# Expert results scattered to token order, second matrix and biases read through registers, first matrix copied by ScalarE in the second layer

## The diff under test

The token's place in the result (twice its number, plus one where the expert is its second choice) travels with each scattered row in two more columns. In the expert stage VectorE works out the target addresses from them, and GpSimd scatters each slot's results to a DRAM tensor in token order; that tensor is read back with one plain load for each batch. The gathers, their indices and the arithmetic for them (`result_rows`) are gone. TensorE, ScalarE and VectorE each load the slot's expert into a register and read the second matrix and the biases in place. The first matrix is still copied to a fixed tile: by VectorE in layer 0, by ScalarE in layer 1. The row buffers of the expert stage go from 4 to 8.

```diff
 def collect_load(sp, R, W, b, buf=0, bufs=1):
     sp.dma_start(R.kept[buf][:, :, :], W.kept[b].rearrange("(t p) c -> p t c", p=P)).then_inc(R.kept_loaded[buf], 16)
+    sp.dma_start(R.got[buf][:, :, :, :], W.token_out[bass.ds(b * (TOP * T), TOP * T), :]
+                 .rearrange("(t p j) c -> p t j c", p=P, j=TOP)).then_inc(R.got_loaded[buf], 16)
...
 def experts_tensor(pe, nc, R, X, W):
...
             pe.wait_ge(X.w1_ready, c + 2)
-            pe.wait_ge(X.turned_ready, c + 2)
+            if R.layer == 1:
+                pe.wait_ge(X.turned_ready, c + 2)
...
         if is_slot(R, s - 1):
-            pe.wait_ge(X.tail_ready[i], X.before // 2 + i4 * 2 + (k - 1) // 2 + 1)
+            e = expert_of(pe, R, s - 1)
             pe.wait_ge(X.hidden_ready, c)
...
                 last = mm(W.m_ps[:, i, 0:C], X.hidden[:, (k - 1) % 4, f * P:(f + 1) * P],
-                          X.tile_tail[:, (k - 1) % 4, f * C:(f + 1) * C],
+                          X.tail[:, bass.ds(e, 1), f * C:(f + 1) * C].rearrange("p a f -> p (a f)"),
                           start=(f == 0), stop=(f == R.chunks - 1))
...
 def experts_scalar(act, nc, R, X, W):
...
         if is_slot(R, s + 1):
-            act.wait_ge(X.tail_ready[(k + 1) % 2], X.before // 2 + i4 * 2 + (k + 1) // 2 + 1)
+            e = expert(s + 1, k + 1)
             act.wait_ge(X.up_full, c + 2)
...
-                                            bias=X.tile_tail[:, (k + 1) % 4, R.chunks * C + f:R.chunks * C + f + 1])
+                                            bias=X.tail[:, bass.ds(e, 1), R.chunks * C + f])
             last.then_inc(X.hidden_ready, 1)
-        if is_slot(R, s + 2) and k % 2 == 1:
...
-            nc.scalar.activation(X.tile_tail[:, (k + 2) % 4, :], X.tail[:, bass.ds(e, 1), :]
-                                 .rearrange("p a f -> p (a f)"), ACT.Copy).then_inc(X.tail_ready[k % 2], 1)
-        if is_slot(R, s - 2):
-            act.wait_ge(X.out_ready, c - 1)
-            act.dma_start(W.sorted_out[bass.ds((s - 2) * P, P), :], X.out[:, (k - 2) % 4, :]
-                          ).then_inc(X.out_written[(k - 2) % 4], 16)
+        if is_slot(R, s + 2) and R.layer == 1:
+            e = expert(s + 2, k + 2)
+            if begun(c + 1):
+                act.wait_ge(X.up_full, c + 1)
+            nc.scalar.activation(X.tile_w1[:, (k + 2) % 2, :], X.w1[:, bass.ds(e, 1), :].rearrange("p a f -> p (a f)"),
+                                 ACT.Copy).then_inc(X.w1_ready, 1)
...
 def experts_vector(dve, nc, R, X, W):
...
             v.tensor_copy(X.rows_t[:, i, :], turned[i][:, 0:P]).then_inc(X.turned_ready, 1)
-            if k % 2 == 0:
...
+            if R.layer == 0:
+                e = expert(s + 2, k + 2)
+                v.tensor_copy(X.tile_w1[:, i, :], X.w1[:, bass.ds(e, 1), :].rearrange("p a f -> p (a f)")).then_inc(X.w1_ready, 1)
...
+            v.scalar_tensor_tensor(X.ids[:, b:b + 1], X.rows[:, (k - 1) % 8, C + 1:C + 2], W.numbers[:, bass.ds(e, 1)],
+                                   X.rows[:, (k - 1) % 8, C:C + 1], ALU.not_equal, ALU.add)
+            v.tensor_tensor(X.out[:, b, :], W.m_ps[:, (k - 1) % 2, 0:C],
+                            X.tail[:, bass.ds(e, 1), R.chunks * (C + 1):].rearrange("p a f -> p (a f)"),
+                            ALU.add).then_inc(X.out_ready, 1)
...
 def experts_gpsimd(pool, nc, R, X, W):
...
-            nc.gpsimd.tensor_copy(X.tile_w1[:, (k + 2) % 2, :], X.w1[:, bass.ds(e, 1), :]
-                                  .rearrange("p a f -> p (a f)")).then_inc(X.w1_ready, 1)
+        if is_slot(R, s - 1):
+            b = (k - 1) % 4
+            pool.wait_ge(X.out_ready, c)
+            pool.indirect_dma_start(W.token_out, bass.IndirectOffsetOnAxis(ap=X.ids[:, b:b + 1], axis=0),
+                                    X.out[:, b, :], None).then_inc(X.out_written[b], 16)
...
-def gather(pool, nc, R, W, b, turn, k, buf=0, bufs=1):
...
-    pool.indirect_dma_start(R.got[buf][:, t, j, :], None, W.sorted_out[0:R.slots * P, :],
-                            bass.IndirectOffsetOnAxis(ap=R.got_row[:, turn, t, j:j + 1], axis=0)
-                            ).then_inc(R.gathered[buf], 16)
...
-def result_rows(dve, nc, R, W):
```

More of the change, by code:

```diff
@@ L550, in body @@
         for slot in range(SLOTS):
-            if slot == 0 and has(n + 3) and layer == 1:
-                collect_index(dve, nc, Q, n + 3, turn)
             groups = schedule[slot] if has(n + 1) else []
@@ L698, in body @@
                 scatter(pool, nc, R, W, n - 3, cur, slot - 8)
-            if 1 <= slot <= 8 and has(n + 3) and layer == 1:
-                gather(pool, nc, Q, W, n + 3, turn, slot - 1)
             if slot == 13 and has(n + 3) and layer == 1:
@@ L754, in body @@
         if has(n - 2):
-            b, src = n - 2, R.total[:, :, :] if layer == 0 else R.rows[:, nxt, :, :]
+            b, src = n - 2, R.total[:, :, :] if layer == 0 else R.rows[:, nxt, :, 0:C]
             if layer == 1:
@@ L807 @@
 MAX_E = 14
+ROW = C + 2
 class Routing:
@@ L838, in __init__ @@
             "seen new rank hot_rank row_f row".split())
[L839 to L842, removed]
+        (self.got_stats, self.got_mean_var, self.got_rstd) = (bufs[name] for name in
+            "got_stats got_mean_var got_rstd".split())
+        (self.tiles, self.tiles_i, self.marks, self.table_f, self.table) = (bufs[name] for name in
+            "tiles tiles_i marks table_f table".split())
         (self.pad_row, self.passed, self.table_step, self.counts_full, self.tiles_ready,
@@ L847, in __init__ @@
             "marks_ready table_full table_ready pad_ready".split())
-        self.row_all, self.weight = (sb(name, [P, TILES, TOP]) for name in ("row_all", "weight"))
+        self.weight = sb("weight", [P, TILES, TOP])
         (self.place_step, self.choice_step, self.var, self.rstd_ready, self.eps_added, self.step, self.rows_ready) = (sem(name) for name in
@@ L866, in __init__ @@
                 "nt_ready mix_full sum_ready".split())
-        self.gathered = [ctx.enter_context(nc.semaphore(f"r{layer}_gathered{i}")) for i in range(layer + 1)]
+        self.got_loaded = [ctx.enter_context(nc.semaphore(f"r{layer}_got_loaded{i}")) for i in range(layer + 1)]
         self.kept_loaded = [ctx.enter_context(nc.semaphore(f"r{layer}_kept_loaded{i}")) for i in range(layer + 1)]
@@ L886, in routing_buffers @@
         got=[shared[:, 0:2 * TT, :].rearrange("p (t j) c -> p t j c", j=TOP)], kept=[shared[:, 2 * TT:3 * TT, :]],
-        rows=sb("rows", [P, NB, TT, C]), turned=sb("turned", [P, T]),
+        rows=sb("rows", [P, NB, TT, ROW]), turned=sb("turned", [P, T]),
         square_sum=sb("square_sum", [P, 2, TT]), rstd=sb("rstd", [P, 3, TT]),
@@ L945, in x_norm @@
         for t in range(TT):
-            out = R.rows[:, turn, t, :] if R.layer == 1 else R.normed[:, t, :]
+            out = R.rows[:, turn, t, 0:C] if R.layer == 1 else R.normed[:, t, :]
             last = nc.vector.tensor_scalar(out, A.x[:, b * TT + t, :], A.minus_mean[:, bass.ds(b * TT + t, 1)],
@@ L1042, in place @@
             dve.wait_ge(R.scattered, MOVES * b)
+        v.tensor_copy(R.rows[:, turn, :, C], W.token[:, bass.ds(b * TT, TT)])
+        v.tensor_copy(R.rows[:, turn, :, C + 1], R.best_f[:, :, 0])
         v.tensor_copy(R.row[:, turn, :, :], R.row_f[:, :, :]).then_inc(R.row_ready, 1)
-        v.tensor_copy(R.row_all[:, bass.ds(b * TT, TT), :], R.row_f[:, :, :]).then_inc(R.place_step, 1)
+        v.tensor_reduce(R.new[:, 0:E], R.chosen[:, :, 0:E].rearrange("p t e -> p e t"), AX.X, ALU.add).then_inc(R.place_step, 1)
         dve.wait_ge(R.place_step, step + 3)
-        v.tensor_reduce(R.new[:, 0:E], R.chosen[:, :, 0:E].rearrange("p t e -> p e t"), AX.X, ALU.add).then_inc(R.place_step, 1)
-        dve.wait_ge(R.place_step, step + 4)
         v.tensor_tensor(R.seen[:, 0:E], R.seen[:, 0:E], R.new[:, 0:E], ALU.add).then_inc(R.seen_ready, 1)
@@ L1098, in route_gpsimd_rows @@
     pool.wait_ge(R.rstd_ready, 2 * b + 2)
-    nc.gpsimd.tensor_tensor(R.rows[:, turn, :, :], R.total[:, :, :], spread(R.rstd[:, 2, :], 2, [P, TT, C]),
+    nc.gpsimd.tensor_tensor(R.rows[:, turn, :, 0:C], R.total[:, :, :], spread(R.rstd[:, 2, :], 2, [P, TT, C]),
                             ALU.mult).then_inc(R.rows_ready, 1)
@@ L1122, in route_turn_rows @@
     for t in range(TT):
-        last = nc.tensor.transpose(W.misc[:, t * P:(t + 1) * P], R.rows[:, turn, t, :], W.ident[:, :])
+        last = nc.tensor.transpose(W.misc[:, t * P:(t + 1) * P], R.rows[:, turn, t, 0:C], W.ident[:, :])
     last.then_inc(R.ft_full, 1)
@@ L1292, in __init__ @@
         self.tile_w1 = sb("tile_w1", [P, 2, F])
-        self.tile_tail = sb("tile_tail", [P, 4, R.chunks * C + R.chunks + C])
-        self.rows = sb("rows", [P, 4, C])
+        self.rows = sb("rows", [P, 8, ROW])
+        self.ids = sb("ids", [P, 4], U32)
         self.rows_t = sb("rows_t", [P, 2, P])
@@ L1315, in tile_events, with tile_sweep @@
     events["rows_loaded"] = [sem(f"rows_loaded{i}") for i in range(4)]
```

(97 more changed lines are left out.)

83 lines of the change are left out of this document (31 added, 52 removed).

## The program it belongs to

```python
logits = x @ gate_w.T
probs = jax.nn.softmax(logits, axis=-1)
top2_p, top2_i = jax.lax.top_k(probs, 2)
w = top2_p / jnp.maximum(top2_p.sum(-1, keepdims=True), 1e-10)
hh = jnp.einsum('nd,edf->nef', x, w1) + b1
hh = jax.nn.gelu(hh, approximate=False)
all_out = jnp.einsum('nef,efd->ned', hh, w2) + b2
out0 = all_out[n, top2_i[:, 0]]
out1 = all_out[n, top2_i[:, 1]]
moe_out = w[:, 0:1] * out0 + w[:, 1:2] * out1
result = jnp.clip(x + moe_out, -100.0, 100.0)
```

## The kernel as it stood

| what | value |
|---|---|
| time, median of 3 runs (lowest to highest) | 2729.49 us (2726.81 to 2734.53) |
| profiled execution, its own time | 2734.48 us |
| profiled execution, its span | 2732.7 us |
| TensorE (PE) busy | 2058.7 us, 75% of the span |
| VectorE (DVE) busy | 1719.0 us, 63% |
| ScalarE (ACT) busy | 1409.8 us, 52% |
| GpSimd (POOL) busy | 1128.9 us, 41% |

### Profiler output for the unedited kernel

One profiled execution on the slowest core, in us unless ns is written; L12 is line 12 of the kernel. 1 busy time (PEld: TensorE's weight loads), 2 busy tenths in 40 slices (PEclk: granted clock), 3 DMA queues, 4 the chain that ended last, 5 costly groups with the idle time before them and its releaser, 6 DMA issues.

```text
span 2732.7 us, 64218 instructions
## 1 busy us (share of the span) xinstructions
PE 2058.7 (75%) x17604; PEld 1336.3 (49%) x17788; DVE 1719.0 (63%) x5052; ACT 1409.8 (52%) x3258; POOL 1128.9 (41%) x1397
## 2 busy tenths in 40 slices
PE   1899999898999947999179988888888882788000
PEld 0355455444555547999135544544455541677000
DVE  3777777777777524343478877877777754444444
ACT  0366666565666615777126655556555661566000
POOL 1112444343433354333533345445454325322776
PEclk9899999999999958999579999999999995899555
DMA  5232234222332032222334333433334303233222
GB/s 147 62 100 66 68 97 104 71 68 80 91 100 69 26 101 61 69 69 66 92 87 116 87 88 107 115 84 91 83 102 111 80 25 109 84 96 94 85 85 80
DMA packets 232254, 233.42 MB, mean 85 GB/s; under 512 B 31324, under 2 KB 211996, under 8 KB 223740
## 3 DMA queue, kind: packets, MB, share of 16 engines
q1 hardware_dynamic: 172608, 176.42, 24.3%
q0 software_dynamic: 17088, 35.03, 4.7%
q10 hardware_dynamic: 42300, 18.78, 2.4%
HBM read 127.76 MB, written 103.42 MB: 85 GB/s over the span
## 4 chain that ended last, share of the span: by engine, by line
PE 43%; DVE 19%; issue 13%; POOL 9%; ACT 6%; DMA 4%; ACTq 3%; SPq 1%; DVEq 1%; another core or an unknown queue 0%; POOLq 0%
PE o_ps L196 7%; DVE neg_max L493 6%; PE m_ps L218 5%; PE s_ps L1363 5%; PE m_ps L1373 5%; PE s_ps L180 5%; POOL last_got_sb L1213 4%; PE m_ps L213 4%; PE s_ps L178 3%; DMA k_stack<-stack_dram 3%; PE misc L238 2%; ACT probs L377 2%; ACTq L1410 1%; PE misc L297 1%; ACT x_hidden L1395 1%
## 5 line engine op out<-in xcount | busy, mean ns | idle before, releaser
L493 DVE TENSOR_REDUCE neg_max<-m_ps 128x1 f32<-128x384 f32 (+3 forms) x1408 | 861.9, 638 | 336.3 <-PE m_ps L218 283.3
L377 ACT ACTIVATE probs<-s_ps 128x1024 f32<-128x1024 f32 (+3 forms) x1024 | 693.5, 702 | 435.5 <-PE s_ps L180 411.6
L218 PE MATMUL m_ps<-k_stack,q_stack 128*128 128x128 bf16 (+3 forms) x1984 | 496.7, 307 | 0.0
L213 PE MATMUL m_ps<-causal_sb,ident_sb 128*128 128x128 bf16 (+2 forms) x1408 | 356.9, 253 | 173.1 <-DVE neg_max L493 106.8
L180 PE MATMUL s_ps<-q_stack,k_stack 128*128 128x384 bf16 (+3 forms) x1928 | 477.4, 299 | 0.0
L178 PE MATMUL s_ps<-ident_sb,causal_sb 128*128 128x128 bf16 x2048 | 412.9, 222 | 36.0 <-ACT probs L377 18.5
L196 PE MATMUL o_ps<-probs,v_aug 128*32 128x512 f32 (+3 forms) x4096 | 382.9, 446 | 0.6
L1200 POOL DMA_INDIRECT sorted_in<-route_rows,route_row x256 | 255.6, 998 | 174.3 <-DVE route_row L1043 107.0
L1395 ACT ACTIVATE x_hidden<-s_ps,x_tile_tail 128x128 f32<-128x128 f32 x828 | 243.7, 367 | 103.0 <-PE s_ps L1363 63.3
L213 PEld LDWEIGHTS m_ps<-causal_sb,ident_sb 128*128 128x128 bf16 x1408 | 138.8, 99 | 318.2 <-DVE neg_max L493 239.0
L1459 POOL COPY x_tile_w<-x_w 128x512 f32 (+1 forms) x278 | 151.1, 544 | 307.6 <-PE s_ps L1363 307.6
(11 more groups left out here) (205 smaller groups left out, 2829.0 us busy)
## 6 DMA issues: line engine op xcount, KB each, us to landing
q_stack<-stack_dram SPq DMA_DIRECT2D x64, 512.0 KB, 7.4
k_stack<-stack_dram SPq DMA_DIRECT2D x64, 512.0 KB, 9.1
stack_dram<-part SPq DMA_DIRECT2D x64, 384.0 KB
x_rows<-sorted_in SPq DMA_DIRECT2D x278, 64.0 KB, 1.8
sorted_out<-x_out ACTq DMA_DIRECT2D x278, 64.0 KB, 1.6
stack_dram<-part SPq DMA_DIRECT2D x64, 256.0 KB
stack_dram<-part SPq DMA_DIRECT2D x64, 128.0 KB
kept_dram<-route_shared SPq DMA_DIRECT2D x16, 256.0 KB, 2.3
```

Source lines behind the costliest of these rows:

```text
L213: mm(bank[:, :, keys - P:keys], W.ident16[:, :], W.causal[:, :].unsqueeze(1).to_broadcast([P, heads, P]), start=True, stop=False, skip_gro ...
L218: last = mm(bank[:, h - h0, :], A.q_stack[:, nxt, pair, qt * P:(qt + 1) * P], A.k_stack[:, nxt, half, pair, 0:keys], start=False, stop=(h ...
L377: do(A.probs[:, g % 4, :, 0:T - kt * P], W.s_ps[:, 2 * (g % 2):2 * (g % 2) + 2, 0:T - kt * P], ACT.Exp, scale=SCALE).then_inc(A.probs_read ...
L493: v.tensor_reduce(A.neg_max[:, ph, qt, h0:h0 + heads], W.m_ps[:, g % 2, 0:heads * (qt + 1) * P].rearrange("p (h k) -> p h k", h=heads), AX ...
```

## Expected

TensorE bounds the first expert stage, the ScalarE loop the second, VectorE the last stage after the change. Terms -70 - 20 + 110 + 20 = +40 us give 2768 us, 8 times in 10 between 2695 and 2850.

## Timing with the edit

New time over old: 1.0662, so slower.

The kernel after takes 2910.86 us (median of 4 runs, 2909.16 to 2914.66), the kernel before 2730.66 us beside it. The ratio is 1.0662 with a 95% interval of 1.0643 to 1.0681. The profiled execution has a span of 2912.8 us, 180.1 us more than before.

What follows compares the result with a forecast made beforehand.

Steps and rivals of the forecast that it cites:

- The loop through ScalarE: Second expert stage: ScalarE's copy behind the activation closes a loop of 2.2 us a slot, before about 1.3; +110 us.
- the product's time in that loop: Second expert stage: the first product enters the loop's sum of 2.2 us a slot with 0.61 us.
- The last stage: Last stage: one plain load per batch replaces eight gathers; VectorE sets the pace, about 7.5 us a batch; -70 us.
- The first expert stage: First expert stage: TensorE has no slack; if part of a 0.31 us register load shows, 136 slots lose about 20 us.
- The row arithmetic and GpSimd's relief: Before each expert stage VectorE drops row arithmetic, -10 us; in the second attention GpSimd is relieved, -10 us; both estimates.
- The rival for a faster kernel: Expert stages: registers fetched ahead, loop closes in 1.75 us, TensorE loses nothing; about 2680 us; chance of faster 0.25.

## Afterwards

### Why the prediction was wrong

The direction was right: slower was forecast, about 2768 us and at most 2850, and 2911 us came. The mechanism named for it was right too, and its size was not.

**The loop through ScalarE.** The step was: ScalarE copies the first matrix of slot s+2 behind the activation of s+1, so first product, activation, copy and next first product form a loop of 2.2 us in place of 1.3 us a slot, and the second expert stage loses 110 us. The loop is the main cause of the outcome. With the copy and its register load put ahead of the activation, and nothing else changed, the kernel took 2726.92 us in place of 2910.86 us, 0.9997 of the time before, and the stage 228.6 us in place of 410.6. With the copy on ScalarE alone put into the kernel before, that took 2837.23 us against 2727.66 us, with 2.17 us a slot and 112 us more in the stage. That it meets the forecast's 2.2 us and 110 us so closely is partly luck: there the product took 0.78 us in the mean and not 0.61, and the handover to ScalarE and the wait before the copy were shorter than read, 0.04 and 0.19 us in a slot where 0.11 and 0.31 had been put in.

**The step that failed is the product's time in that loop.** It was put in as 0.61 us, read at a granted clock of 1.00. In the kernel after TensorE was granted 0.50 in the stage, its lower level of 1.2 GHz, and the product took 1.22 us. Over 142 slots the missing 0.61 us are 87 of the 99 us by which the stage, 410.6 us, is longer than the 312 us forecast; the rest is about 0.1 us a slot, about as much as the handover from the product to ScalarE was put in too short (0.24 us where 0.11 was read, with ScalarE's register arithmetic in the chain; the handover behind the copy, put in as 0.12 us without a row that shows it, was 0.05). The stage before took 195.7 us, 1.38 us a slot (the forecast's 1.3 us a slot doesn't give its "about 200"), so it lost 215 us in place of 110. That the low clock is a cost of its own was shown by adding work: four products of the identity with itself on TensorE in each slot, whose results nothing reads, raised the clock to 1.00, and the kernel after became 67.5 us faster, 2843.34 us. The Trainium skill, "TensorE: Matmul & The Clock Gate", Part 1, says that the array runs at 1.2 or 2.4 GHz by how busy it has lately been; the trace agrees, with 0.50 granted in the stage of the kernel after and 1.00 with the added products. By that rule a loop that makes TensorE wait in every slot can cost twice, and the forecast took only the first cost.

**The last stage.** Said was -70 us, since one plain load for each batch replaces eight gathers and VectorE then sets a pace of 7.5 us a batch. It went from 204.4 to 135.9 us, -68.5 us. VectorE's last addition of each batch, with first and last start in us, shows the pace:

```profile
L1235 DVE TENSOR_TENSOR x_sb<-x_sb,last_kept_sb x16: 691/693/694, 2793.4 to 2909.3; 128x512 f32 x12, 128x512 f32<-128x512 f32 x4
```

15 batches in 115.9 us are 7.7 us each; 1.6 us of it VectorE waits for a step of GpSimd (25.3 us in 16 batches). This term held, with its mechanism.

**The first expert stage.** Said was +20 us, from TensorE's own register load; that VectorE now copies the first matrix was named but given no price. The stage lost 37 us. From a first product's weight loads to the second product's, where TensorE's load stands, a slot went from 0.89 to 0.96 us, some 10 us in 136 slots. From there to the next first product it went from 1.01 to 1.19 us, some 25 us, and the rows put that on VectorE. VectorE now copies the whole first matrix there for every slot and loads its register before it. Its rows of the stage (busy us and mean ns, then idle time before and what ended it):

```profile
L1422 DVE COPY x_tile_w<-x_w 128x512 f32 x135 | 57.7, 427 | 70.9 <-issue 70.9
L1432 DVE TENSOR_TENSOR x_out<-m_ps,x_tail 128x128 f32<-128x128 f32 x135 | 39.4, 292 | 0.3 <-issue 0.3
L1430 DVE SCALAR_TENSOR_TENSOR x_ids<-x_rows,numbers_sb 128x1 uint32<-128x1 f32 x135 | 29.6, 220 | 73.6 <-PE m_ps L1357 51.3 <-issue 22.3
```

Each copy is preceded by 0.53 us without work, 70.9 us in the stage, and the first product follows the copy. First two groups of weight loads before, without a gap, then two slots after:

```profile
1201.62 0.97 PEld L1363 LDWEIGHTS s_ps<-x_rows_t,x_tile_w 128*128 128x128 f32 x8
...
1202.51 0.97 PEld L1373 LDWEIGHTS m_ps<-x_tile_tail,x_hidden 128*128 128x128 f32 x8
```

```profile
1230.57 0.43 DVE L1422 COPY x_tile_w<-x_w 128x512 f32 x1 [0.52 <-issue]
...
1231.05 0.97 PEld L1347 LDWEIGHTS s_ps<-x_rows_t,x_tile_w 128*128 128x128 f32 x8
...
1232.02 0.97 PEld L1357 LDWEIGHTS m_ps<-x_tail,x_hidden 128*128 128x128 f32 x8
...
1232.55 0.43 DVE L1422 COPY x_tile_w<-x_w 128x512 f32 x1 [0.54 <-issue]
...
1233.03 0.97 PEld L1347 LDWEIGHTS s_ps<-x_rows_t,x_tile_w 128*128 128x128 f32 x8
```

The copies end at 1231.00 and 1232.98 us, and the weight loads of the first product begin 0.05 us later; so they do in 93 of 133 slots. With a second register load on TensorE the stage grew by another 44 us, but before the second products (66.2 us of idle time there), and the wait for VectorE was gone. So TensorE's read was priced about twice too high, and the larger part of the loss, VectorE's copy with its register load, was put at nothing; this second part rests on the trace and was not tried by itself.

**The row arithmetic and GpSimd's relief.** Said was -10 us each: VectorE no longer computes the rows to gather before each expert stage, and GpSimd no longer gathers during the second attention. Between the expert stages the kernel gained 2.7 us in all, and the first product of the first stage stood at 1041.6 us before and at 1040.9 us after. Ahead of the second expert stage GpSimd alone is at work, before as after (first row before, then two after; its busy time is the last before the clock):

```profile
2320.00:2330.00 10.00, 0.00 (x0) 0.00 (x0) 0.00 (x0) 0.00 (x0) 6.21 (x8) 0.50 0.14 46
```

```profile
2340.00:2350.00 10.00, 0.00 (x0) 0.00 (x0) 0.00 (x0) 0.00 (x0) 7.85 (x9) 0.50 0.13 42
2350.00:2360.00 10.00, 0.00 (x0) 0.00 (x0) 0.00 (x0) 0.00 (x0) 7.56 (x9) 0.50 0.16 52
```

It scatters the last rows and the padding, and the stage's loads wait for it, so VectorE's arithmetic had not been on the path: in the kernel before its last step began at 2313 us, and the stage's first product at 2332.6 us. For the attention between, 1026 us, only the lengths were compared: GpSimd was busy 324 us there in place of 452 us, and the stretch did not get shorter by more than those 2.7 us.

**The rival for a faster kernel.** It said that the engines fetch the registers ahead, so that the loop closes in 1.75 us a slot, for about 2680 us (by the forecast's own terms 2688). The copy still started 0.28 to 0.35 us behind the activation in the slots that were read, 0.31 us in the mean of 128 slots.

In sum, the terms were -70 for the last stage, -20 for the arithmetic and the relief, +110 for the second expert stage and +20 for the first, together +40 us; measured were -68.5, about -3, +215 and +37, together 180 us. The missing 140 us are 105 of the second stage, 17 of the first, 17 of the gains that did not come, and 1.5 of the last stage.

### What to carry to other kernels

When work moves to another engine, write down in which order that engine does it, and look for a loop over one step of the pipeline: a copy put behind the very operation that it feeds costs product plus activation plus copy for each step, however idle the engines look. Then ask what the loop does to TensorE's clock, for the durations that go into the sum were read at the clock of the old schedule. Here the copy, moved from behind the activation to ahead of it, took 182 us off the stage, from 410.6 to 228.6 us.

### What was not expected of the hardware

The clock did not follow the stage's start or the loop alone. The full change and the copy on ScalarE alone, put into the kernel before, run similar loops; the one was granted 0.50 nearly throughout (0.50 in the window from 2400 to 2770 us, a short rise to 0.59 ahead of it), the other 0.92 in the mean of its stage, with falls to 0.50 in between. With four added products in each of the stage's first seven slots the clock rose to 1.00 (2380 to 2390 us) and was back at 0.50 from 2400 us on. The two loops differ in the time that TensorE waits beside the product: in the slots read, the handover to ScalarE and the wait before the copy are 0.24 and 0.28 us in the full change, 0.04 and 0.19 us in the other. Whether that decides was not tried and stays open.

A register load from on-chip memory is not small beside work of this size. For the second expert stage after, the loads and the arithmetic on their values between 2522.0 and 2525.2 us show (count, then ns at least, in the median and at most):

```profile
L1323 DVEq FUSED_REGOPS  x3: 57/57/190, 2522.1 to 2525.0; - x3
L1323 PEldq TENSOR_LOAD <-route_table x2: 299/304/310, 2522.2 to 2525.1; - x2
L1323 DVEq TENSOR_LOAD <-route_table x2: 306/308/311, 2522.2 to 2525.1; - x2
...
L1323 ACTq TENSOR_LOAD <-route_table x1: 275/275/275, 2523.8 to 2523.8; - x1
```

About 0.3 us on each engine, whatever it does with the value; VectorE's copy of 512 columns itself takes 0.43 us.
